# The linear-attention stage: one query bank in eight exponentiated and summed per head on ScalarE, the token normalising on ScalarE, small scalings folded or on GpSimd

### What does this kernel compute?

```python
def _L0_xattn_ref(x, context, Wq, Wkv, Wout, b_out, g):   # 8 heads of 64; x is _layernorm(x)
    q = jnp.einsum('oc,bcn->bon', Wq, x)
    kv = jnp.einsum('oc,bcn->bon', Wkv, context)
    k, v = jnp.split(kv, 2, axis=1)
    ...
    q = jax.nn.softmax(split_heads(q), axis=-2) * scale
    k = jax.nn.softmax(split_heads(k), axis=-1)
    ctx = jnp.einsum('bhdn,bhen->bhde', k, v)
    out = jnp.einsum('bhde,bhdn->bhen', ctx, q)
    ...
    out = jnp.einsum('oc,bcn->bon', Wout, out) + b_out[None, :, None]
    mean = jnp.mean(out, axis=1, keepdims=True)
    var = jnp.var(out, axis=1, keepdims=True)
    return (out - mean) * jax.lax.rsqrt(var + 1e-05) * g
x = x + _L0_xattn_ref(_layernorm(x, axis=-1), ctx_4096, ...)
```

### What does the change do?

One query bank in eight (BY_HEAD = 3) is no longer shifted and summed by VectorE. Its maximum is written negated, and ScalarE makes eight exponentials of 128x64 out of PSUM with that bias, each with its own sum; the bank is then free when ScalarE is done. The token normalising of tiles 1 to 15 goes from VectorE to ScalarE, as x * rstd + (-mean * rstd), with two small GpSimd instructions for the bias. The scaling of the channel mean by 1/64 is folded into the deviation, and that of the variance goes to GpSimd. In the two attention stages the last slots have the sum ahead of one addition to X, and the shift behind one.

```diff
             def query_max(t, u, i):
                 dve.wait_ge(s["lg"], t * 2 * UN + 2 * i + 2)
-                nc.vector.reduce_max(qmax[:, u, i, :], heads_of(queries_ps(i)[:, :]), AX.X).then_inc(s["qmax"], 1)
+                nc.vector.reduce_max(qmax[:, u, i, :], heads_of(queries_ps(i)[:, :]), AX.X,
+                                     negate=i == BY_HEAD).then_inc(s["qmax"], 1)
             def query_shift(t, u, i):
+                if i == BY_HEAD:
+                    return
             def query_sum(t, u, i):
+                if i == BY_HEAD:
+                    return
             def query_share(t, u, i):
-                dve.wait_ge(s["qsum"], t * UN + i + 1)
+                if i == BY_HEAD:
+                    dve.wait_ge(s["qexp"], t * UN + i + 1)
+                else:
+                    dve.wait_ge(s["qsum"], done(t, i))
...
             def query_exp(t, u, i):                       # ScalarE
-                act.wait_ge(s["qsub"], t * UN + i + 1)
+                if i == BY_HEAD:
+                    act.wait_ge(s["qmax"], t * UN + i + 1)
+                    for h in range(H0):
+                        ex = nc.scalar.activation(q[:, u, i, DH0 * h:DH0 * h + DH0], queries_ps(i)[:, DH0 * h:DH0 * h + DH0],
+                                                  ACT.Exp, bias=qmax[:, u, i, h:h + 1], accum_out=qsum[:, u, i, h:h + 1])
+                    ex.then_inc(s["qexp"], 1)
+                    return
+                act.wait_ge(s["qsub"], done(t, i))
...
+            def normed(t, u):                             # ScalarE, step 3; no longer in VectorE's step 3
+                act.wait_ge(s["nmr"], t + 1)
+                act.wait_ge(s["xs_lo"], t * 2)
+                nc.scalar.activation(xln[:, :], c.X[:, t, :], ACT.Identity, bias=nmr[:, u:u + 1], scale=rstd[:, u:u + 1])\
+                  .then_inc(s["xln"], 1)
...
             def deviation(t):
-                nc.vector.tensor_scalar(cmean[:, :], cmean[:, :], 1.0 / S, None, ALU.mult).then_inc(s["cmean"], 1)
-                dve.wait_ge(s["cmean"], t + 1)
-                nc.vector.tensor_tensor(dev[:, :, :], yt, per_channel(cmean), ALU.subtract).then_inc(s["dev"], 1)
+                nc.vector.scalar_tensor_tensor(dev[:, :, :], per_channel(cmean), -1.0 / S, yt, ALU.mult, ALU.add)\
+                  .then_inc(s["dev"], 1)
...
             def scaled(t):                                # GpSimd; gone from VectorE's variance(t)
+                c.wait_alone("pool", pool, s["vsum"], t + 1)
+                nc.gpsimd.tensor_scalar(cvar[:, :], cvar[:, :], 1.0 / S, EPS, ALU.mult, ALU.add).then_inc(s["veps2"], 1)
...
             def key_logits(t, u, i):                      # TensorE
-                    pe.wait_ge(s["qsub"], t * UN + i - 1)
+                    if i - 2 == BY_HEAD:
+                        pe.wait_ge(s["qexp"], t * UN + i - 1)
+                    else:
+                        pe.wait_ge(s["qsub"], done(t, i - 2))
```

More of the change, by code:

```diff
@@ L915, in softmax_scale, with softmax_max @@
                 dve.wait_ge(s["sc"], at("sc", 2 * m + 2))
+            def softmax_max(m):
+                nc.vector.reduce_max(mx[:, :], sc_ps[:, :, :], AX.X).then_inc(s["max"], 1)
             def softmax_shift(m, j):
-                nc.vector.reduce_max(mx[:, :], sc_ps[:, :, :], AX.X).then_inc(s["max"], 1)
                 dve.wait_ge(s["max"], m + 1)
@@ L967, in slot @@
                     if soft and t == 1:
+                        softmax_max(m - 1)
                         softmax_shift(m - 1, j - 1)
@@ L986, in last_slots @@
                         softmax_scale(NS - 1, SLOTS - 1)
-                        softmax_shift(NS - 1, SLOTS - 1)
+                        softmax_max(NS - 1)
+                    if n == 2:
+                        softmax_sum(NS - 1, SLOTS - 1)
                     if n:
@@ L990, in last_slots @@
                         accumulate(m, j, t)
-                    if n == 2:
-                        softmax_sum(NS - 1, SLOTS - 1)
+                    if n == 1:
+                        softmax_shift(NS - 1, SLOTS - 1)
                 m, j, t = last(LAST - 1)
@@ L1473, in softmax_mask, with softmax_max, softmax_shift @@
                   .then_inc(s["masked"], 1)
-            def softmax_shift(m, j):
+            def softmax_max(m):
                 dve.wait_ge(s["masked"], m + 1)
                 nc.vector.reduce_max(mx[:, :], sc_ps[:, :, :], AX.X).then_inc(s["max"], 1)
+            def softmax_shift(m, j):
                 dve.wait_ge(s["max"], m + 1)
@@ L2587, in stage_linear @@
     s = c.names("lin", "w_in g_in col_in w_hi w_lo gmm g ctx_in0 ctx_in1 cxt_in0 cxt_in1 cs_hi cs_lo stats mean_var veps rstd "
-                       "xln xs_hi xs_lo lg kmax kexp qmax qsub qexp qsum qrcp q krow tk ktev kc kcev mt mtev tq qdev out y "
-                       "ytr csum cmean dev sq vsum veps2 rstd2 z ztr added")
+                       "negm nmr xln xs_hi xs_lo lg kmax kexp qmax qsub qexp qsum qrcp q krow tk ktev kc kcev mt mtev tq qdev out y "
+                       "ytr csum dev sq vsum veps2 rstd2 z ztr added")
     UN = 2 * KC
@@ L2602, in stage_linear @@
         st, mv = sb("st", [P, 2, 6]), sb("mv", [P, 2, 2])
-        veps, rstd = sb("veps", [P, 2]), sb("rstd", [P, 2])
+        veps, rstd, negm, nmr = (sb(x, [P, 2]) for x in ("veps", "rstd", "negm", "nmr"))
         xln = sb("xln", [P, D])
@@ L2624, in stage_linear, with done @@
         per_channel = lambda x: x[:, :].unsqueeze(2).to_broadcast([P, UN, S])
+        BY_HEAD = 3
+        def done(t, i):
+            return t * (UN - 1) + i + 1 - (i >= BY_HEAD)
         there = lambda t: not isinstance(t, int) or 0 <= t < TILES
@@ L2671, in norm @@
                 nc.gpsimd.tensor_scalar(veps[:, u:u + 1], mv[:, u, 1:2], EPS, None, ALU.add).then_inc(s["veps"], 1)
+                nc.gpsimd.tensor_scalar(negm[:, u:u + 1], mv[:, u, 0:1], -1.0, None, ALU.mult).then_inc(s["negm"], 1)
                 pool.wait_ge(s["veps"], t + 1)
@@ L2674, in norm @@
                     .then_inc(s["rstd"], 1)
+                pool.wait_ge(s["rstd"], t + 1)
+                pool.wait_ge(s["negm"], t + 1)
+                nc.gpsimd.tensor_tensor(nmr[:, u:u + 1], negm[:, u:u + 1], rstd[:, u:u + 1], ALU.mult).then_inc(s["nmr"], 1)
             def context_rest(t, u):
@@ L2786, in variance @@
                 nc.vector.reduce_sum(cvar[:, :], sq[:, :, :], AX.X).then_inc(s["vsum"], 1)
-                dve.wait_ge(s["vsum"], t + 1)
-                nc.vector.tensor_scalar(cvar[:, :], cvar[:, :], 1.0 / S, EPS, ALU.mult, ALU.add).then_inc(s["veps2"], 1)
             def add(t):
@@ L2814, in pair @@
                         norm(t + 2, u)
-                    if j == 3 and there(t + 2):
-                        normed(t + 2, u)
                     if j == 3 and there(t - 2):
@@ L2901, in pair @@
                         key_exp(t + 1, 1 - u, j)
+                    if j == 3 and there(t + 2):
+                        normed(t + 2, u)
                     if j == 4 and there(t + 2):
@@ L2928, in key_logits @@
                     pe.wait_ge(s["cs_lo"], t + 1)
-                    wait(pe, "qsub", t * UN)
+                    wait(pe, "qsub", done(t, 0) - 1)
                 elif i == 1:
@@ L2942, in query_logits @@
                     pe.wait_ge(s["xs_lo"], t * 2 + 2)
-                    wait(pe, "qsub", t * UN - 1)
+                    wait(pe, "qsub", done(t, 0) - 2)
                 else:
```

### What did one profiled run look like?

How to read it: one execution, slowest core, us unless ns; L and a number is a source line. 1 busy time by engine, 2 the same in 40 slices (tenths; PEclk the granted TensorE clock), 3 DMA queues, 4 the chain that set the end, 5 groups by cost and what they waited for, 6 DMA issues and landing times. The chain is left out here.

```text
span 3251.5 us, 53455 instructions
## 1 busy us (share of the span) xinstructions
PE 2998.6 (92%) x18640; PEld 2388.0 (73%) x18640; DVE 1956.3 (60%) x3264; ACT 1340.2 (41%) x3568; POOL 1127.4 (35%) x1039
## 2 busy tenths in 40 slices
PE   8999968988867769999999999988999999999978
PEld 6888835555546648888888888767788888888866
DVE  5545389999836556555665656565555455545555
ACT  3222257777744234444444444322333333333333
POOL 0234235555512123333334333344412221222124
PEclk9999979999988979999999999989999999999988
DMA  5333421001020011111111111001111111111101
GB/s 183 98 103 94 145 66 30 22 26 29 13 101 27 1 49 56 43 44 45 43 56 43 49 43 40 17 10 46 43 59 43 57 38 59 48 48 45 36 18 53
DMA packets 171173, 168.20 MB, mean 52 GB/s; under 512 B 10864, under 2 KB 142576, under 8 KB 164512
## 3 DMA queue, kind: packets, MB, share of 16 engines
q1 hardware_dynamic: 170432, 165.80, 16.9%
q10 hardware_dynamic: 608, 0.53, 0.1%
HBM read 127.50 MB, written 38.80 MB: 51 GB/s over the span
## 5 line engine op out<-in xcount | busy, mean ns | idle before, releaser
L912 DVE TENSOR_TENSOR X<-X,at_ps_wo 128x512 f32<-128x512 f32 x128 | 88.0, 688 | 304.0 <-PE at_ps_wo L760 303.9
L671 POOL TENSOR_TENSOR at_prob<-at_prob,at_rc 128x1024 f32<-128x1024 f32 x32 | 61.0, 1905 | 593.4 <-DVE at_rc L926 593.4
L1465 DVE TENSOR_TENSOR at_q_tok<-at_ps_q,at_rr 128x512 f32<-128x512 f32 x128 | 88.2, 689 | 253.2 <-POOL at_rr L1184 253.0
L1352 ACT ACTIVATE at_q_tok<-at_ps_q 128x128 f32<-128x128 f32 x512 | 134.5, 278 | 221.2 <-PE at_ps_q L1228 220.5
L1228 PE MATMUL at_ps_q<-at_wq_hi,at_xt_hi 128*128 128x512 f32 x512 | 214.4, 419 | 10.8 <-DVE at_xt_lo L1505 9.5
L428 PE MATMUL kv_bank<-kv_w_hi,kv_ct_hi 128*128 128x512 f32 x512 | 206.7, 404 | 16.1 <-DVE kv_w_lo L262 16.1
L2685 POOL TENSOR_TENSOR lin_q<-lin_q,lin_qrcp 128x512 f32<-128x512 f32 x128 | 143.9, 1124 | 221.0 <-DVE lin_qrcp L2757 218.6
L1281 PE MATMUL at_ps_wo<-at_wo_hi,at_ot_hi 128*128 128x512 f32 x512 | 211.4, 413 | 6.2 <-DVE X L1461 5.9
L715 PE MATMUL at_ps_q<-at_xt_hi,at_wq_hi 128*128 128x512 f32 x512 | 212.7, 416 | 1.4 <-DVE at_xt_lo L945 1.4
L760 PE MATMUL at_ps_wo<-at_wo_hi,at_ot_hi 128*128 128x512 f32 x512 | 200.6, 392 | 7.5 <-DVE X L912 5.9
L428 PE MATMUL kv_bank<-kv_w_hi,kv_ct_lo 128*128 128x512 f32 x512 | 203.7, 398 | 0.0
(11 more groups left out here) (356 smaller groups left out, 8317.1 us busy)
## 6 DMA issues: line engine op xcount, KB each, us to landing
at_v_raw<-v_scratch SPq DMA_DIRECT2D x256, 128.0 KB, 3.1
v_scratch<-kv_vsb SPq DMA_DIRECT2D x32, 512.0 KB, 3.6
kT_scratch<-kv_kts SPq DMA_DIRECT2D x32, 512.0 KB, 4.1
at_wq_raw<-wq_dram SPq DMA_DIRECT2D x16, 1024.0 KB, 5.2
at_k<-kT_scratch SPq DMA_DIRECT2D x64, 256.0 KB, 2.8
at_wo_raw<-wo_dram SPq DMA_DIRECT2D x16, 1024.0 KB, 5.7
lin_ctx<-ctx_dram SPq DMA_DIRECT2D x30, 256.0 KB, 4.1
X<-wkv_dram SPq DMA_DIRECT2D x6, 1024.0 KB, 10.8
```

The costliest lines, as they stand in the source:

```text
L671: nc.gpsimd.tensor_tensor(half, half, over_keys(rc[:, :]), ALU.mult).then_inc(s["prob"], 1)
L912: nc.vector.tensor_tensor(tile, tile, wo_ps[:, :], ALU.add).then_inc(s["xacc"], 1)
L1352: nc.scalar.activation(q_tok[:, t % 2, h, :], q_ps[t % 2][:, h, :], ACT.Square, accum_out=ssq[:, t % 2, h:h + 1])\
L1465: nc.vector.tensor_tensor(q_tok[:, t % 2, :, :], q_ps[t % 2][:, :, :], rr[:, t % 2, :].unsqueeze(2).to_broadcast([P, GROUP, HD]), ALU.mult)\
```

### How fast was the old version?

| what | value |
|---|---|
| profiled execution | 3253.25 us, span 3251.5 us |
| the stage in the trace | about 426 us to 935 us |
| one tile, from one channel mean (L2778) to the next | 587.48 to 617.47, 29.99 us |
| busy in 600 to 630 us | PE 26.96, DVE 27.95, ACT 21.72, POOL 15.74 us; granted clock 0.94 |
| VectorE, mean ns of one: query shift L2747, query sum L2753 | 681, 678 |
| VectorE: mean scaling L2780, variance scaling L2788, token normalising L2726 | 557, 564, 498 |
| VectorE: deviation L2782 | 692 |
| ScalarE: query exponential L2866, key exponential L2861 and its sum read-out | 644, 689 and 196 |
| GpSimd: a scalar operation on 128x1 (L2671), the power on 128x1 (L2673) | 221, 565 |

### What did the forecast say?

VectorE was to bound only some 12 of 30 us per tile; 0.53 less about 0.4 us gave some 0.13, or 2 us over 14 tiles, plus 1.4 at the start, 0.9 at the end: 3249 us, range 3236 to 3259.

### What happened to the run time?

New time over old: 1.0019, so close to no change.

The kernel after took 3257.26 us, the median of 20 runs (3252.84 to 3263.69), against 3250.22 us of the kernel before in 20 runs (3246.31 to 3258.0). The ratio is 1.0019, with a 95% interval of 1.0012 to 1.0026: slower by 0.19%, where 3249 us, a little faster, had been forecast. The execution that was profiled took 3263.69 us, the longest of its 20, so the two traces differ by 10.5 us of span where the medians differ by 7.0.

What follows compares the result with a forecast made beforehand.

Steps and rivals of the forecast that it cites:

- Where the tile is bound: Each tile: TensorE paces it to step 5's logits, then VectorE to the last shift, some 12 of 30 us.
- The chain on ScalarE: Step 4 of each tile: eight exponentials take 1.5 to 2.0 us, delaying the key exponential and all behind 0.2 to 0.7 us.
- The mean scaling: At the channel mean, in VectorE's stretch: saves 0.59 us, less perhaps 0.06 us for a slower deviation, 0.53 us a tile.
- The strongest way to the other side: Exponentials take 0.3 us or more, ScalarE 1.1 us late, 0.6 us lost per tile, 3260 us; slower had chance 0.15.
- The gains at the start and the end of the stage: Linear stage: about 1.4 us gained at the start, where VectorE is busy nearly throughout, about 0.9 us at the serial end.
- the variance scaling: Behind the tile's last shift, where TensorE already runs; moving it was counted as no gain.
- The normalising: Moved to ScalarE, it fits an idle gap of step 3; VectorE's saving there mostly becomes a longer wait.
- The order of the last attention slots: Last slots of the attention stages: the new order is worth less than 1 us either way.

### Why the kernel became slower, and the prediction was wrong

**The main cause.** Eight short exponentials per tile occupy ScalarE for 2.33 us in step 4. ScalarE works in order, so its key exponential, its copies and its next query exponential all come 1.09 us later. VectorE's sum of step 5 then waits 1.50 us for the query exponential (0.41 before), and from this sum to the last shift of the tile VectorE sets the pace. Put alone into the kernel before, the change of this one bank made it slower by 22.6 us (3270.92 against 3248.32 us). The kernel after with this bank alone put back took 3224.65 us, 32.6 us less than the 3257.26 us of the kernel after, and 23.7 us less than the kernel before in the same rounds. The other parts of the change were good; the bank used up more than they gave. The 3257.26 us lie inside the range that was given (3236 to 3259 us), but on the slower side of the kernel before, where a faster kernel had been forecast.

**Where the tile is bound: right.** The prediction had TensorE pace the first part of a tile and VectorE the last 12 of 30 us, so that the shift and sum saved in steps 3 and 4 would become a longer wait for logits. VectorE's wait there went from 0.61 to 1.00 us, with 0.60 us more for the sums of the moved bank, and the tile gained nothing from them. With the same saving moved to bank 5, in the part that VectorE paces, the kernel took 3201.71 us, and a tile 26.96 us.

**The chain on ScalarE: right mechanism, wrong size.** This is the step that failed. The eight exponentials were put at 1.5 to 2.0 us and the delay at 0.2 to 0.7 us, about 0.4; they took 2.33 us and the delay was 1.09 us (the one exponential in their place and 0.64 us of idle time behind it had taken 1.28 us, and the eight start 0.04 us later). The mean scaling, forecast at 0.53 us net of a slower deviation, gave 0.59 us, as the deviation did not get slower. Together that makes +0.50 us a tile where -0.13 was forecast; between tiles with the same clock +0.57 us was measured (30.17 to 30.74 us), and the 0.07 us between the two are not explained. The size came from squares of 128x128 that follow each other every 0.25 us and have no bias. The exponentials have one, read per partition, and follow each other every 0.29 us; with the bias left out it was 0.20 us, inside the 0.18 to 0.25 us that had been estimated, and the kernel took 3240.2 us, 8.1 us less than the kernel before. The hint was in the profile: activations of 128x512 from PSUM with a bias took 0.69 us, copies without one 0.59 us.

The Trainium skill, page "ScalarE: Activation LUTs", section "What ACT_TABLE_LOAD costs", says that each operand of one value per partition adds about 93 ns to an activation, and that neighbours overlap by about 93 ns. On the operand the trace agrees: 0.29 less 0.20 us is 0.09 us. On the overlap it does not, for these activations with sums: they last 0.34 us and start 0.29 us apart, which is an overlap of 0.05 us. Its formula for an activation with such a bias, 280 ns and 0.833 ns per element, gives 333 ns for 64 elements, as an estimate from that page; the trace has a median of 338 ns.

**The strongest way to the other side: it is what happened.** The prediction named it, 0.3 us for each exponential, ScalarE 1.1 us late, 0.6 us a tile and 3260 us, and took the smaller size for likelier; slower had a chance of 0.15.

**The gains at the start and the end of the stage: wrong.** 1.4 us was forecast for the first tile, since VectorE is busy nearly all the time there. From the first logits to the first channel mean it took 4.3 us more. Two waits of that stretch are for the eight exponentials themselves, TensorE's for the bank (1.84 us at 436.15 us, and 0.76 us at 462.96 us). With the bank put back on VectorE the same stretch took 73.5 us, 0.7 us less than before, so the bank alone turns a small gain into the loss; how it divides among single waits was not taken apart. At the serial end 0.9 us was forecast; from the thirteenth channel mean to the last addition to X it took 0.3 us less (67.9 and 67.6 us).

**TensorE's clock left out, and the variance scaling put at nothing.** The variance scaling was counted as worthless because TensorE already runs when it comes. That held where the clock had fallen behind the wait for the last shift, which makes TensorE the slower one. Where the clock stayed up, TensorE waited for VectorE's mixed matrix 0.81 and 0.66 us before, and 0.33 us with the scalings moved and the bank on VectorE. In the kernel after the clock fell in every full tile, so that neither the variance scaling nor a full clock gave anything back. The rows do not tell why two tiles of the kernel before, with the same wait of 2.71 us, kept their clock, nor why eight of the twelve did with the bank on VectorE again, with a wait of 2.11 us in each.

**The normalising: right.** It was to fit an idle gap of ScalarE, and it delayed the copy of the keys by 0.06 us (0.75 us behind the start of the transposes, 0.69 us before).

**The order of the last attention slots: open.** It was put at less than 1 us either way, and in the two traces everything behind the linear stage took 0.7 us less. But that stretch, with the same code, took 2324.9 us in the trace of the kernel after and 2318.7, 2318.2 and 2317.6 us in those of the kernels without the bank, with bank 5 and without the bias, so one pair of traces cannot show 1 us. The medians point to more. In each of these four kernels the median differs from that of the kernel before by 3.0 to 5.4 us less than the stage does (the kernel after: 7.0 against 12.4 us), while in the one with the old order, which had the bank alone changed, it differs by 0.7 us more. As an estimate from these numbers, the new order may have gained 3 to 5 us. No run changed it alone, so this is not shown.

### What carries over to other kernels?

Work taken off the busiest engine shortens a loop only in the stretch that this engine paces, and work put on another in-order engine must fall where that one waits: moving the same eight exponentials from bank 3 to bank 5 was worth 55.6 us, and with them there the kernel took 22.9 us less than with none. Price a split instruction by its count and its operands, not by its elements: eight activations of 64 columns with a bias and a sum took 2.33 us, where one of 512 columns without either took its engine 0.53 us from start to start. And if the prediction's range of a term reaches near the break-even, price that term from rows with the same operands before taking the middle.

### What did the runs show of the hardware that was not expected?

- A bias of one value per partition adds 0.09 us to each activation (0.29 us from start to start with it, 0.20 us without, for 128x64 with a sum).
- TensorE's granted clock fell from 1.00 to 0.50, its 1.2 GHz level, behind single waits of 2.1 us: in all twelve full tiles of the kernel after, in only four of twelve with the bank on VectorE again, behind waits of the same length, and in none with bank 5 in place of bank 3, where the wait was 0.62 us. In the kernel with the bank on VectorE, a tile with the fall took 29.18 us and one without 28.02 us, so that a fall cost 1.16 us.
- A row of short activations with sums slowly grows in its recorded durations (0.33 to 0.36 us over the eight) while the starts stay 0.29 us apart. The starts are what is to be summed.
